# Choosing three batches' tokens beside the last products of a gated cross-attention, ranking the last batch in halves, and dequantising the last six x tiles on POOL alone

### Which function is being tuned?

```python
x = x + tanh(g_xattn[0]) * xattn(layernorm(x), ctx_2048)   # x, ctx: 4 batches x 1024 x 1024, both through fp8 blocks of 128
x = x + tanh(g_ffn[0]) * ffn(layernorm(x), ...)

def ffn(hidden_states, w_router, wq, ...):
    scores = einsum('btd,d->bt', hidden_states, w_router)
    _, idx = top_k(scores, 128)               # 128 of the 1024 tokens of each batch
    idx = sort(idx, axis=-1)
    x = hidden_states[b, idx].reshape(512, D)
    h = rms_norm(x, ln1_w)
    ...                                       # rotary attention over the 512 rows, then a gated MLP
    gate = sigmoid(scores[b, idx])
    gated = gate * processed + (1 - gate) * x
    return hidden_states.at[b, idx].set(gated)
```

### What was edited?

The work of choosing is cut up. Its constants and the facts' pieces of batches 0 to 2 are made by POOL in the steps of the last batch, batches 0 and 1 are placed and located inside the last steps, batch 2 right behind the last product, in the same block. Batch 3's score row is spread in two halves: the first half of the row is ranked before `choose_rows`, the second half in it. The gathers stay in `choose_rows`; the last batch's rows are normalised and transposed in two parts. The first weight block is loaded and rounded in the last steps, the second inside `choose_rows`. The last tile's scaling and store move into `choose_rows`. In the last six x tiles ACT no longer shares the dequantising. Buffers are laid out so that this fits.

```diff
+        SHARED = TILES - NT + 2
+        def on_act(t):
+            return KB // 2 if t < SHARED else 0
@@ first stage, POOL
+                    if r > TILES - 4 and r <= TILES:
+                        pool.wait_ge(S["products"], r)
+                        g.weights.first_lo(pool, 0, r - TILES + 3)
-                        pool.tensor_tensor(blocks(xq[i][:, :])[:, ON_ACT:, :], blocks(xq[i][:, :])[:, ON_ACT:, :], spread(x_scale[i][:, :])[:, ON_ACT:, :], ALU.mult).then_inc(S["x_dequant_pool"], 1)
+                        pool.tensor_tensor(blocks(xq[i][:, :])[:, on_act(r + 2):, :], blocks(xq[i][:, :])[:, on_act(r + 2):, :], spread(x_scale[i][:, :])[:, on_act(r + 2):, :], ALU.mult).then_inc(S["x_dequant_pool"], 1)
+                    if r == RANKING + 1:
+                        pool.wait_ge(S["products"], RANKING)
+                        set_consts(pool, nc, g)
+                    if r == RANKING + 2:
+                        pool.wait_ge(S["batch_scored"], RANKED)
+                        split_facts(pool, g, 0, slice(0, RANKING))
@@ first stage, DVE
+                    if r == TILES - 4:
+                        dve.wait_ge(S["counted"], NT)
+                        mark_chosen(dve, g, 0)
+                    if r == TILES - 2:
+                        make_one_hot(dve, g, 0, ps_place)
+                    rank(ranked_in(r)[:2] if r < TILES else ())
+                    if r == TILES - 1:
+                        read_found(dve, g, 0, ps_facts[0])
+                        make_one_hot(dve, g, 1, ps_place)
+                    if r == TILES:
+                        dve.wait_ge(S["counted"], RANKED * NT)
+                        mark_chosen(dve, g, 2)
+                        read_found(dve, g, 1, ps_facts[1])
+                        rank(ranked_in(r)[:1])
...
+                make_one_hot(dve, g, 2, ps_place)
+                dve.wait_ge(S["batch_scored"], RANKED + 2)
+                unread = xq[0][:, :].bitcast(BF16)
+                for c in range(NT // 2, NT):
+                    dve.scalar_tensor_tensor(unread[:, (c - NT // 2) * T // 2:(c - NT // 2 + 1) * T // 2], g.shared_row[:, :T // 2], facts_of(SCORE, RANKING + c), g.choose.ones[:, :], ALU.is_ge, ALU.mult,
+                                             accum_out=g.last_ranks[:, c, 0:1])
+                rank(ranked_in(TILES)[1:])
+                read_found(dve, g, 2, ps_facts[0])
@@ first stage, ACT
+                    if r in (TILES - 5, TILES - 4):
+                        g.weights.first_hi(act, 0, r - TILES + 5)
+                    if r == TILES - 2:
+                        keep_last(0, ps_row[:, :])
+                    if r == TILES:
+                        keep_last(1, ps_o[0][:, :T // 2])
+                        tally(ranked_in(r)[1:])
@@ first stage, PE
+                        if r == TILES:
+                            place_rows(pe, g, 2, ps_place)
+                            pe.wait_ge(S["x1_ready"], TILES - 1)
+                            spread_last(1, ps_o[0])
+                            locate_rows(pe, g, 2, ps_facts[0], 5)
...
+                                    if r == TILES - 3:
+                                        place_rows(pe, g, 0, ps_place)
+                                    if r == TILES - 1:
+                                        locate_rows(pe, g, 0, ps_facts[0], 5)
+                                if n == 14 and r == TILES - 1:
+                                    place_rows(pe, g, 1, ps_place)
+                                if n == 42 and r == TILES - 1:
+                                    locate_rows(pe, g, 1, ps_facts[1], 5)
@@ choose_rows, DVE
-                choose(0, LAST)
-                mark(range(3, NT))
+                for t in range(NT):
+                    if t >= 2:
+                        dve.wait_ge(S["counted"], t - 1)
+                    compare_half(dve, g, t, 1, score_row, above[t % 2][:, :], tie[t % 2][:, :]).then_inc(S["compared"], 1)
+                centre(0)
                 dve.wait_ge(S["counted"], NT)
-                choose(LAST, B)
-                for b in range(LAST - 1):
-                    keep(b)
-                    norm(LAST - 1 + b)
+                mark_chosen(dve, g, LAST)
+                centre(1)
+                make_one_hot(dve, g, LAST, ps_place)
+                read_found(dve, g, LAST, ps_facts)
+                centre(2)
+                keep(0)
+                keep(1)
+                centre(3)
+                centre(4)
+                keep(2)
@@ choose_rows, POOL
+                pool.wait_ge(U.S["x1_stored"], 16 * TILES)
                 for b in range(LAST):
                     gather(b)
+                invert(0, slice(0, LAST))
+                split_facts(pool, g, 1, slice(LAST * NT, B * NT))
                 gather(LAST)
-                g.weights.round_lo(pool, 0, 0)
+                invert(1, slice(LAST, B))
+                for i in range(4):
+                    pool.wait_ge(S["hi_kept"], i + 1)
+                    g.weights.first_lo(pool, 1, i)
```

More of the change, by code:

```diff
@@ L57, in compare, with compare_half, count_half @@
     return dve.scalar_tensor_tensor(tie, score_row[:, at:at + P], own, g.before[:, :], ALU.is_equal, ALU.mult, accum_out=g.ranks[:, b, c, 1:2])
+def compare_half(dve, g, c, half, score_row, above, tie):
+    b, H = g.LAST, g.NT // 2
+    own = g.token_facts[:, SCORE, b * g.NT + c:b * g.NT + c + 1]
+    row = score_row[:, half * H * P:(half + 1) * H * P]
+    if c // H != half:
+        return dve.tensor_scalar(above, row, own, None, ALU.is_gt if c < half * H else ALU.is_ge)
+    at = c % H * P
+    dve.tensor_scalar(above[:, at:], row[:, at:], own, None, ALU.is_gt)
+    if at:
+        dve.tensor_scalar(above[:, :at], row[:, :at], own, None, ALU.is_ge)
+    return dve.scalar_tensor_tensor(tie, row[:, at:at + P], own, g.before[:, :], ALU.is_equal, ALU.mult, accum_out=g.last_ranks[:, c, 2:3])
+def count_half(act, g, c, half, above):
+    return act.activation(above, above, ACT.Copy, accum_out=g.last_ranks[:, c, half:half + 1])
 def count(act, g, b, c, above):
@@ L67, in keep_clocked, with bytes_left, late_buffers, sem @@
         pe.matmul(out, left, right, start=True, stop=True)
-NEG_MEAN, SQUARES, RSTD = range(3)
+NEG_MEAN, SQUARES, RSTD, SCORE = range(4)
+N_FACTS = 4
+FACTS = 2 + 3 * N_FACTS
+def bytes_left(nc):
+    return nc.sbuf_bytes_remaining
+def late_buffers(nc, ctx, g):
+    B, T, D = g.x.shape
+    NT, LAST = T // P, B - 1
+    c = g.choose = Shared()
+    def sem(name):
+        return ctx.enter_context(nc.semaphore("choose_" + name))
+    with ExitStack() as st:
+        def sb(name, shape, dt=F32):
+            return st.enter_context(nc.sbuf_tensor(name, shape, dt))
+        top = bytes_left(nc)
+        g.weights = WeightStream(nc, st, ctx, D // P, 2 * P)
+        g.causal = sb("causal", [P, P], BF16)
+        g.idx = sb("idx", [P, B], U32)
+        g.row_gate = sb("row_gate", [P, B])
+        g.row_facts = sb("row_facts", [P, B, 3])
+        g.columns = sb("columns", [P, N_COLUMNS])
+        g.pos_row = sb("pos_row", [P, B * K_SEL])
+        g.freq_col = sb("freq_col", [P, 1])
+        kept = bytes_left(nc)
+        c.ones = sb("ones_c", [P, T // 2], BF16)
+        c.after = sb("after", [P, P], BF16)
+        c.place = sb("place", [P, K_SEL])
+        c.batch_first = sb("batch_first", [P, B])
+        c.facts = sb("facts", [P, FACTS, B * NT], BF16)
+        c.rest = [sb(f"rest{i}", [P, N_FACTS, B * NT]) for i in range(2)]
+        c.one_hot = [sb(f"one_hot{i}", [P, NT, K_SEL], BF16) for i in range(2)]
+        c.rank = sb("rank", [P, B, NT])
+        c.chosen = sb("chosen", [P, B, NT], BF16)
+        c.place_at = sb("place_at", [P, B, NT])
+        c.pos = sb("pos", [P, B])
+        c.found = sb("found", [P, B, N_FACTS])
+        c.half_neg = sb("half_neg_c", [P, 1])
+        c.column_rows = sb("column_rows", [P, P])
+        c.ln1 = sb("ln1", [P, D])
+        end = bytes_left(nc)
+    g.kept_bytes, g.hole_bytes = top - kept, kept - end
+    c.S = {n: sem(n) for n in """consts consts_in facts_set pieces_ready ranked chosen placed place_at hot located pos_found idx_found row_found
+        known_var known_inv compared counted pos_spread tanh_half gate centred normed turned hi_kept lo_kept turned_columns""".split()}
+    c.gathered = [sem(f"gathered{b}") for b in range(B)]
@@ new lines, in split_facts @@
+def split_facts(pool, g, part, tiles):
+    c, S = g.choose, g.choose.S
+    pieces = [c.facts[:, 2 + n * N_FACTS:2 + (n + 1) * N_FACTS, tiles] for n in range(3)]
+    rest = g.token_facts
+    for n in range(2):
+        pool.tensor_copy(pieces[n], rest[:, :, tiles]).then_inc(S["pieces_ready"], 1)
+        pool.wait_ge(S["pieces_ready"], part * 5 + 2 * n + 1)
+        pool.tensor_tensor(c.rest[n][:, :, tiles], rest[:, :, tiles], pieces[n], ALU.subtract).then_inc(S["pieces_ready"], 1)
+        pool.wait_ge(S["pieces_ready"], part * 5 + 2 * n + 2)
+        rest = c.rest[n]
```

(143 more changed lines are left out.)

327 lines of the change are left out of this document (154 added, 173 removed).

### Where does the old version spend its time?

One profiled execution on the slowest core, in us unless ns is written; L12 is line 12 of the kernel. 1 busy time (PEld: TensorE's weight loads), 2 busy tenths in 40 slices (PEclk: granted clock), 3 DMA queues, 4 the chain that ended last, 5 costly groups with the idle time before them and its releaser, 6 DMA issues. The chain is left out here.

```text
span 1495.7 us, 19427 instructions
## 1 busy us (share of the span) xinstructions
PE 1348.0 (90%) x6486; PEld 1103.0 (74%) x6487; DVE 960.8 (64%) x1410; ACT 720.3 (48%) x1370; POOL 650.3 (43%) x436
## 2 busy tenths in 40 slices
PE   1299999999998169999999899999999999999997
PEld 0288777778776147777777788888888888888886
DVE  7989999999787677777777524265563256145312
ACT  4889999999677444444444332242322122122210
POOL 3457777776543322222222344344443434344442
PEclk9999999999999589999999999999999999999999
DMA  5667676765432422222222063333333343333331
GB/s 197 211 197 250 234 247 241 247 218 182 155 127 99 141 71 57 57 57 57 56 56 56 19 193 99 85 85 98 99 90 107 84 112 84 104 93 96 101 84 57
DMA packets 179711, 183.28 MB, mean 123 GB/s; under 512 B 6040, under 2 KB 153536, under 8 KB 179648
## 3 DMA queue, kind: packets, MB, share of 16 engines
q1 hardware_dynamic: 177344, 174.11, 37.6%
q0 software_dynamic: 2304, 8.39, 1.6%
HBM read 146.82 MB, written 35.65 MB: 122 GB/s over the span
## 5 line engine op out<-in xcount | busy, mean ns | idle before, releaser
L638 POOL TENSOR_TENSOR w_rest<-w_staged,w_top 128x2048 fp32r<-128x2048 f32 x72 | 331.8, 4609 | 582.1 <-ACT w_top L634 582.1
L634 ACT ACTIVATE w_top<-w_staged 128x2048 fp32r<-128x2048 f32 x72 | 137.8, 1913 | 232.8 <-PE ps_d L1538 124.0
L602 PE MATMUL ps_o<-w_hi,a_hi 128*128 128x512 f32 x512 | 203.9, 398 | 3.4 <-issue 3.0
L602 PE MATMUL ps_o<-w_hi,a_lo 128*128 128x512 f32 x512 | 204.0, 398 | 0.0
L602 PE MATMUL ps_o<-w_lo,a_hi 128*128 128x512 f32 x512 | 200.7, 392 | 0.0
L1511 DVE TENSOR_TENSOR o_lo<-act_t,o_hi 128x512 f32 x32 | 142.8, 4462 | 36.3 <-ACT o_hi L1455 36.3
L602 PEld LDWEIGHTS ps_o<-w_hi,a_hi 128*128 128x128 f32 x512 | 96.7, 189 | 25.2 <-issue 6.9
L1198 PE MATMUL ps_proj<-h_hi,w_top 128*128 128x512 f32 x256 | 107.2, 419 | 6.5 <-DVE w_rot L1120 5.8
L602 PEld LDWEIGHTS ps_o<-w_hi,a_lo 128*128 128x128 f32 x512 | 96.4, 188 | 20.1
L602 PEld LDWEIGHTS ps_o<-w_lo,a_hi 128*128 128x128 f32 x512 | 96.7, 189 | 19.0
L1518 DVE TENSOR_TENSOR x_t<-x_t,ps_d 128x512 f32 x32 | 22.0, 687 | 133.3 <-PE ps_d L1538 133.3
(11 more groups left out here) (288 smaller groups left out, 3097.2 us busy)
## 6 DMA issues: line engine op xcount, KB each, us to landing
x_ring<-in_x_dram SPq DMA_DIRECT2D x32, 512.0 KB, 5.6
x_ahead<-in_x_dram SPq DMA_DIRECT2D x32, 512.0 KB, 3.3
hidden_dram<-x SPq DMA_DIRECT2D x32, 512.0 KB, 4.3
out_dram<-x SPq DMA_DIRECT2D x32, 512.0 KB, 3.8
w_staged<-in_L_ffn_w_gate_dram SPq DMA_DIRECT2D x32, 512.0 KB, 4.3
w_staged<-in_L_ffn_w_up_dram SPq DMA_DIRECT2D x32, 512.0 KB, 5.5
w_staged<-in_L_ffn_w_down_dram SPq DMA_DIRECT2D x32, 512.0 KB, 4.5
c_ahead<-in_ctx_dram SPq DMA_DIRECT2D x26, 512.0 KB, 5.5
```

The source lines that it names most:

```text
L602: last = pe.matmul(ps_o[i][:, cols], left[i][:, k, :], right[w][:, k, cols], start=n % (3 * KB) == 0, stop=n % (3 * KB) == 3 * KB - 1)
L634: act.activation(self.hi[slot][:, :, :], self.staged[slot][:, :, :], ACT.Copy).then_inc(self.hi_ready, 1)
L638: pool.tensor_tensor(self.lo[slot][:, :, :], self.staged[slot][:, :, :], self.hi[slot][:, :, :].bitcast(F32), ALU.subtract).then_inc(self. ...
```

### How long did it take before?

| what | value |
|---|---|
| median of 3 runs | 1497.93 us (1497.27 to 1498.87) |
| profiled execution, its time and its span | 1497.43 us, 1495.7 us |
| busy shares of the span | PE 90%, DVE 64%, ACT 48%, POOL 43% |
| PE busy, 400 to 450 us | 47.08 of 50 us, granted clock 1.00 |
| PE busy, 500 to 520 us | 3.18 of 20 us, granted clock 0.50 |
| PE busy, 520 to 540 us | 11.82 of 20 us (keep-clocked matmuls among it), granted clock 0.70 |
| first projections' wait for DVE `w_rot` L1120 | 5.8 us, one time |

### What happened to the run time?

Run time stayed within half a per cent, up by 0.4%.

The changed kernel took 1504.9 us (median of 5 runs, 1500.74 to 1507.54) where the kernel before took 1498.02 us (5 runs, 1497.27 to 1498.87): a ratio of 1.004, 95% interval 1.0029 to 1.0051. The forecast was 1478 us. The profiled execution took 1505.34 us, with a span of 1503.6 us.

The account below looks back on a forecast made before the run. The prediction took the gap before the first projection as one chain through DVE, ACT, POOL and a gather, so what leaves it is gained. It summed -21 - 4 + 5 = -20 us to 1478 us, range 1469 to 1486 us.

Parts of the forecast that it names:

- the gap: Between the last product of the x tiles and the first projection: 58.6 us shrinks by 21 us to about 37 us.
- the wait behind the angles: After the gap, TensorE's wait of 5.8 us behind DVE's reduction of the angles shrinks by about 4 us.
- the last tiles: In the last x tiles, work moved in from the gap was to cost 5 us.
- POOL's whole-tile dequantising: In six x tiles POOL dequantises all eight blocks, each transpose some 0.6 us later: 3.7 us, unless ACT's freed time returns it.
- all other added work: One-hots, placing matmuls, splitting and weight rounding entering the last tiles: 1 us.
- added work is paid only where TensorE waits longer: In the last eight tiles, work put in was to cost time only where TensorE there waits longer.
- DVE's wait for POOL's power: In the gap, DVE's wait of 5.04 us for POOL's power was to leave.
- the splitting, choosing and one-hots of the first three batches: In the gap, this work of the first batches, 502.99 to 512.45 us, was to leave: 9.5 us.
- half of the ranking: In the gap, the last batch's ranking loses its first half, though four half rows move in: about 3 us.
- From the ranks to the first projection: Late in the gap, unblocking early gathers, normalising in halves and moving weight rounding out were to save about 4 us.
- a way to 1504 us: Slower case: last eight tiles each over 3 us longer, last batch's chain behind batch 1 and 2 leftovers; slower had chance 0.04.

### Why was the prediction wrong?

The prediction forecast 1478 us, faster, from three terms: the gap between the last product of the x tiles and the first projection 21 us shorter, the wait behind the angles 4 us shorter, and 5 us lost in the last tiles. The kernel took 1504.9 us, 0.4% more than the 1498.0 us of before.

**The main cause was not in the sum at all: every matmul of the projections, the output projection and the MLP started 233.3 ns after the one before it, where it had been 226.7 ns.** The change moved the weight buffers away from `h_hi`, so that the moving operands lie 192 bytes past a multiple of 256 from the weights. With 64 unused bytes put ahead of `h_hi` and nothing else changed in the program, the rate went back to 226.7 ns and the kernel took 1486.65 us, 0.9927 of the kernel before (0.9904 to 0.995). And with 192 unused bytes put into the kernel before, which had none of the change, the rate became 233.3 ns and the time 1.0118 of what it was (1.0099 to 1.0138). The output projection and the MLP grew from 625.7 to 642.7 us by it, 17.0 us, where everything else together had become 9.1 us shorter. The step that failed is the tacit one that what stands behind the gap keeps its pace because its instructions are the same.

**The last tiles: mis-sized, the second step that failed.** 5 us were forecast, 3.7 us for POOL's whole-tile dequantising and 1 us for all other added work. From the first product to the last, the stretch grew by 14.7 us (412.5 to 427.2 us), 13.7 us of it in the last eight tiles. There TensorE was idle 6.9 us more, and three stretches of 3.4 us ran at a granted clock of 0.50, where the kernel before had 1.00 all through: some 5.1 us lost, an estimate from these rows. The prediction said that added work is paid only where TensorE waits longer; it had no term for the clock behind the wait. It also priced the added work by its busy time, and not by what TensorE would wait for: TensorE met the placing matmuls of batch 1 in the middle of the last tile before DVE had marked that batch, and stood 4.4 us with the products behind them. With these matmuls moved 22 matmuls later the products took 7.1 us less and the kernel 1499.5 us, about 4.5 us less by the ratios. With ACT sharing the dequantising again the products took 3.8 us less. That this is close to the 3.7 us forecast is partly luck: TensorE was idle only 1.8 us less, and the rest is mostly one half-clock stretch fewer, which also happened once with POOL alone.

**The gap: right in its total, by two misses that cancel.** 21 us were forecast, 19.1 us measured (58.6 to 39.5 us). Up to the ranks of the last batch 17.5 us should have left: DVE's wait for POOL's power, the splitting, choosing and one-hots of the first three batches, and half of the ranking. This part went from 35.8 to 24.4 us, 11.4 us less. The wait and the splitting left it, but of the three one-hots only those of batches 0 and 1. That of batch 2 stayed, and DVE ranked batch 2 before it came to the last tile, so that the last batch's scores were spread 11.0 us behind the last product, where it had been 6.1 us. From the ranks to the first projection, where 4 us were forecast, it was 7.7 us (22.8 to 15.1 us).

**The wait behind the angles: right.** 4 us were forecast. The operation on DVE that had taken 4.97 us while POOL rounded the second weight block took 0.69 us, and TensorE's wait for the rotated rows fell from 5.8 to 1.2 us. The Trainium skill, "SBUF — State Buffer", "Who interferes with whom", says that a DVE instruction with two SBUF inputs contends with a GpSimd instruction that reads SBUF. The trace before agrees: both read two buffers in SBUF, and the slow DVE operation ended at 550.11 us, half a microsecond behind POOL's, which ended at 549.56 us.

With the buffers' distance restored, the spans differ from before by +12.4 us up to the last product, -18.2 us in the gap and -6.4 us in the attention, and the ratio is 0.9927, some 11 us. Against the forecast of -20 us that is 9 us short, by the last tiles (7 us) and the gap (3 us), while the attention gave 2 us more than forecast.

The prediction also named a way to 1504 us: each of the last eight tiles over 3 us longer, and the last batch's chain starting behind leftovers of batches 1 and 2. That the time came out so close is luck. The tiles grew by 1.7 us each on average. The leftovers did delay the last batch's scores, by 5 us, but the gap still shrank by 19.1 us; what made the kernel slower was the rate of the matmuls behind it.

### What carries over to other kernels?

A change that moves buffers changes more than the instructions in its diff. Compare the start-to-start distance of the same matmuls before and after, far away from the change, before explaining a total: 6.6 ns in 230 is hard to see in one row and cost 17 us over 2,688 matmuls. Where it has moved, look at the distance between stationary and moving operands; a few unused bytes ahead of one of them are a cheap trial. And an instruction put between the matmuls of a busy TensorE costs what it waits for, and what the granted clock loses behind that wait, so put it behind the point at which its input is ready, not where its result would be welcome. Last, check a forecast term by term: here two terms of the gap were off by 6 and by 4 us and the total looked right.

### What was not expected of the hardware?

- The rate of matmuls of 128 x 128 by 512 columns in float32r depends on the distance between weights and moving operand in a partition: 226.7 ns at a multiple of 256 bytes, 228.9 ns at 64 past one, 233.3 ns at 192 past one. Only these three were tried, at five places, and that 256 is the period is read from them, not shown. By what mechanism it comes is open. Nothing ties it to other engines' work: in the changed kernel each 100 us between 1000 and 1400 us has 430 or 431 matmuls, while DVE was busy for 37 to 58 us of them. The Trainium skill, "SBUF — State Buffer", "SBUF: two separate sides", says that TensorE never waits on anyone at the engines' ports. The steady counts agree as far as other engines go; but the rate did depend on where TensorE's own two operands lay.
- The granted clock fell to 0.50 in the last tiles behind stands of TensorE of 2.50, 2.51 and 4.38 us, for 3.4 us each time. Behind the stands of 1.80 us in the kernel before it did not fall, and behind one of 2.50 us in the changed kernel with 64 bytes ahead of `h_hi` it did not either. So one profile more or less with such a stretch moves a stage by some 1.7 us.
- Slower matmuls did not lengthen the attention. With 192 bytes in the kernel before, the stretch of 545 to 850 us had a mean granted clock of 0.97 where it had been 0.94, and projections and attention took 311.5 us instead of 314.6 us, although each of their 768 full-width projection matmuls was slower. These are single profiles, and over all its executions the mean granted clock differed less (0.975 in four, 0.973 in thirteen of the kernel before), so that the slower matmuls raised the clock is not shown.
